# A decoder layer on eight cores: reordering the work ahead of the attention tiles, with more fillers and some loads on ScalarE's queue

## What was changed

The routing weights and constants leave first_sb for a load of their own; that load, the second half of chunk 0 and the self values' weights go out on ACT's queue, in place of SP's. Chunk 3 is loaded ahead of the cross query weights. ACT runs one exponential on a constant before its first wait. The two fillings of keep_warm at the start are 14 matmuls (12 before) and, new, 6 more after the routing product. GpSimd takes the high part of chunk 0's first half over from ACT. 16 pieces, not 12, are made ahead of the first tile; pieces 11 to 13 stand between the self attention's projection and the turning of its normed rows, pieces 14 and 15 on either side of the cross queries. Of the 12 cycles, four make 1 piece and eight make 2. The up weights' magnitudes are taken ahead of the cycles, and the self values and cross queries are each copied by two engines out of two banks. The ternary, finish and late-row steps move by a cycle or more. The arithmetic stays the same.

```diff
-BEFORE = 12
-LATE = (2,) * CYCLES
-
-
-UP_MAGNITUDES = (0, 0, 2, 2)
-DOWN_MAGNITUDES = (0, 0, 1, 1)
-HIGHS = {3: 1, 4: 4, 5: 6}
-LOWS = {3: 2, 4: 5, 5: 7}
+BEFORE = 16
+LATE = (2, 1, 1, 2, 2, 1, 1, 2, 2, 2, 2, 2)
+
+
+DOWN_MAGNITUDES = (0, 1, 1, 2)
+HIGHS = {4: 2, 5: 6}
+LOWS = {3: 0, 4: 3, 5: 7}
 SUMS_AT = 3
-TERNARY_AT = (3, 4, 4, 5, 6, 6, 9, 10)
-FINISH_AT = (8, 9)
-LATE_ROWS_AT = 10
-
-
-WARM_FIRST, WARM_OUT, WARM_NORM = 12, 3, 23
+TERNARY_AT = (4, 5, 5, 6, 6, 9, 9, 10)
+FINISH_AT = (7, 8)
+LATE_ROWS_AT = 3
+GAIN_AT = 8
+
+
+WARM_FIRST, WARM_LOAD, WARM_OUT, WARM_NORM = 14, 6, 3, 23
...
-F_QK, F_R, F_KC = KD * 128, KD * 512, KD * 544
-F_ALL = F_KC + K_ALL
+K_ID, K_DH, K_COS, K_SIN = 0, 128, 144, 160
+C_BQ2, C_BK2, C_BV2, C_BR, C_RS = 176, 178, 180, 182, 183
+C_HALF, C_BQ2H = 184, 186
+K_ALL = 188
+
+F_QK, F_ALL = KD * 128, KD * 512
...
+        consts_sb = sb("consts_sb", [128, KD * 32 + K_ALL])
+        w1r = consts_sb[:, 0:KD * 32].rearrange("p (k n) -> p k n", k=KD)
+        kc = consts_sb[:, KD * 32:KD * 32 + K_ALL]
         ident = kc[:, K_ID:K_ID + 128]
-        d8 = kc[:, K_D8:K_D8 + 8]
         d2 = kc[:, C_HALF:C_HALF + 2]
-        dj = kc[:, K_DJ:K_DJ + 2]
...
             sp.dma_start(first_sb[:, :], first).then_inc(first_in, 16)
             sp.dma_start(half0[:, :], values_0).then_inc(half_in[0], 16)
-            sp.dma_start(half1[:, :, :], ctx_0b).then_inc(half_in[1], 16)
             sp.dma_start(wk_raw[:, :], w_k).then_inc(wk_in, 16)
             chunk(1)
-            sp.dma_start(wv1[:, :, :], w_v1).then_inc(wv1_in, 16)
             chunk(2)
             sp.dma_start(wo[:, :, :], w_o).then_inc(wo_in, 16)
             sp.dma_start(xt[:, :], x).then_inc(x_in, 16)
             sp.dma_start(re[:, :], rows_early[R_BO1:R_BO1 + D].partition_broadcast(128)).then_inc(re_in, 16)
+            chunk(3)
             sp.dma_start(wq2[:, :, :], w_q2).then_inc(wq2_in, 16)
             sp.dma_start(mski[:, :], mask).then_inc(mask_in, 16)
             sp.dma_start(up_raw[:, :], w_up).then_inc(up_in, 16)
             sp.dma_start(down_raw[:, :], w_down).then_inc(down_in, 16)
-            chunk(3)
             chunk(4)
...
+            def queries_keys():
+
+                te.wait_ge(first_in, 16)
+                for k in range(KD):
+                    te.matmul(S[2][:, 0:384], xTt[:, k, :], w1[:, k, :], start=k == 0, stop=False)
+                te.wait_ge(set_ones, 1)
+                te.wait_ge(brow_in, 16)
+                te.matmul(S[2][:, 0:384], ones[0:1, :], brow[0:1, 0:384], start=False, stop=True).then_inc(qk_ready, 1)
+
             def route():
-                te.wait_ge(first_in, 16)
+                te.wait_ge(consts_in, 16)
                 for b in range(B):
                     for k in range(KD):
                         mm = te.matmul(S[3][32 * b:32 * b + 32, 0:SLOT], w1r[:, k, :],
                                        xTt[:, k, SLOT * b:SLOT * b + SLOT], start=k == 0, stop=k == KD - 1)
                 mm.then_inc(route_ready, 1)
-
-            def queries_keys():
-
-                for k in range(KD):
-                    te.matmul(S[2][:, 0:384], xTt[:, k, :], w1[:, k, :], start=k == 0, stop=False)
-                te.wait_ge(set_ones, 1)
-                te.wait_ge(brow_in, 16)
-                te.matmul(S[2][:, 0:384], ones[0:1, :], brow[0:1, 0:384], start=False, stop=True).then_inc(qk_ready, 1)
...
-                    for k in range(KD):
+                    for k in range(KD + 1):
                         for j in range(2):
-                            te.matmul(S[3][SLOT * j:SLOT * j + SLOT, 128 + 128 * b:256 + 128 * b],
-                                      xTt[:, k, SLOT * b:SLOT * b + SLOT], wv1[:, k, :], start=k == 0, stop=False)
-                    for j in range(2):
-                        mm = te.matmul(S[3][SLOT * j:SLOT * j + SLOT, 128 + 128 * b:256 + 128 * b],
-                                       ones[0:1, 0:SLOT], brow[0:1, R_BV1:R_BO1], start=False, stop=True)
+                            o = S[3 - j][SLOT * j:SLOT * j + SLOT, 128 * b:128 * b + 128]
+                            if k < KD:
+                                te.matmul(o, xTt[:, k, SLOT * b:SLOT * b + SLOT], wv1[:, k, :], start=k == 0, stop=False)
+                            else:
+                                mm = te.matmul(o, ones[0:1, 0:SLOT], brow[0:1, R_BV1:R_BO1], start=False, stop=True)
...
-                te.wait_ge(vbd_ready, 2)
+                for j in range(2):
+                    te.wait_ge(vbd_ready[j], 1)
...
-                        mm = te.matmul(S[3][:, 128 * j:128 * j + 128], wq2[:, k, 128 * j:128 * j + 128],
+                        mm = te.matmul(S[3 - 3 * j][:, 0:128], wq2[:, k, 128 * j:128 * j + 128],
                                        x1T[:, k, :], start=k == 0, stop=k == KD - 1)
-                mm.then_inc(q2_ready, 1)
...
+            queries_keys()
             route()
-            queries_keys()
+            keep_warm(S[0], WARM_LOAD)
             parts(0, 2, (0,))
             turn_queries_keys()
-            parts(0, 2, (1,))
             parts(2, 4, (0,))
+            parts(0, 4, (1,))
             self_scores()
             parts(0, 2, (2,))
-            parts(2, 4, (1,))
             parts(4, 6, (0,))
+            parts(2, 4, (2,))
             masks()
-            parts(2, 4, (2,))
             parts(4, 6, (1, 2))
-            parts(6, 8, range(2))
+            parts(6, 8, range(3))
             self_values()
             turn_exponentials()
             parts(8, 10, range(2))
             self_products()
-            parts(6, 8, (2,))
             turn_reciprocals()
             parts(8, 10, (2,))
+            pieces(10, 11)
             self_project()
-            pieces(10, 11)
+            pieces(11, 14)
             turn_rows()
-            pieces(11, BEFORE)
+            pieces(14, 15)
             cross_queries()
+            pieces(15, BEFORE)
...
-            def first_high(h):
-
-                se.wait_ge(half_in[h], 16)
-                se.copy(chi[:, 0, h, :, :], c0_raw[h]).then_inc(chi0_ready[h], 1)
+            def self_values(j):
+
+                rows_j = slice(SLOT * j, SLOT * j + SLOT)
+                se.wait_ge(set_zero, 4)
+                se.wait_ge(v1_ready, 1)
+                se.copy(vbd[rows_j, :, :, HD * j:HD * j + HD].rearrange("p b g d -> p (b g) d"),
+                        S[3 - j][rows_j, 0:D].rearrange("p (h d) -> p h d", d=HD)).then_inc(vbd_ready[j], 1)
...
             se.dma_start(brow[:, :], rows_early[0:R_BO1].partition_broadcast(1)).then_inc(brow_in, 16)
+            se.dma_start(consts_sb[:, :], consts).then_inc(consts_in, 16)
+            se.dma_start(half1[:, :, :], ctx_0b).then_inc(half_in[1], 16)
+            se.dma_start(wv1[:, :, :], w_v1).then_inc(wv1_in, 16)
+            se.wait_ge(set_ones, 2)
+            se.activation(table[:, :], neg_half[:, :], ACT.Exp)
             se.wait_ge(set_cols, 1)
             se.wait_ge(route_ready, 1)
             se.activation(er[:, :], S[3][0:SLOT, 0:SLOT], ACT.Exp, bias=nbr[0:SLOT, :], scale=-1.0).then_inc(er_ready, 1)
-            first_high(0)
             split_weights(0)
+            se.wait_ge(half_in[1], 16)
+            se.copy(chi[:, 0, 1, :, :], c0_raw[1]).then_inc(chi0_ready[1], 1)
             se.wait_ge(qT_ready, 1)
             se.copy(qT[:, :, :].rearrange("p j n -> p (j n)"), S[0][:, 0:256]).then_inc(qT_copied, 1)
-            first_high(1)
-            take_pieces(0, 2)
             split_weights(1)
             split_high(1)
-            take_pieces(2, 4)
+            take_pieces(0, 4)
+            split_high(2)
             self_exponentials(0)
+            take_pieces(4, 5)
             self_exponentials(1)
-            take_pieces(4, 6)
+            take_pieces(5, 6)
+            self_values(1)
             for h, copied in enumerate((pTa_copied, pTb_copied)):
                 se.wait_ge(pT_ready, h + 1)
                 se.copy(pT[:, 4 * h:4 * h + 4, :].rearrange("p g n -> p (g n)"), S[h]).then_inc(copied, 1)
+            take_pieces(6, 8)
             se.wait_ge(recT_ready, 1)
             se.copy(recT[:, :], S[2][:, 0:D]).then_inc(recT_copied, 1)
-            split_high(2)
-            take_pieces(6, 11)
+            take_pieces(8, 10)
+            split_high(3)
+            take_pieces(10, 11)
+            for part in range(2):
+                magnitudes(part)
+            take_pieces(11, 13)
+            magnitudes(2)
+            take_pieces(13, 14)
             se.wait_ge(x1T_ready, 1)
             se.copy(x1T[:, :, :].rearrange("p j n -> p (j n)"), S[2][:, 0:256]).then_inc(x1T_copied, 1)
-            take_pieces(11, BEFORE)
+            magnitudes(3)
+            take_pieces(14, 15)
+            src = S[0][:, 0:128].rearrange("p (b q) -> p b q", b=B)[:, :, 0:SEQ]
+            se.wait_ge(q2_ready, 2)
+            for e in range(2):
+                se.activation(qbd[:, :, 1, e, :], src, ACT.Identity, bias=kc[:, C_BQ2H + e:C_BQ2H + e + 1],
```

(84 more changed lines are left out.)

## The program it belongs to

```python
# x (16, 56, 256), ctx_2048 (16, 1500, 256), mask (16, 1500); 16 heads of 16
x = layernorm(x + self_attention(x))      # top-k routing mask, 8 kv heads, RoPE
q, k, v = x @ Wq.T + bq, ctx @ Wk.T + bk, ctx @ Wv.T + bv
scores = clip(q @ k.T / 4, -50, 50)
scores = where(mask > 0.5, scores, -50)
delta = rs * ((softmax(scores) @ v) @ Wo.T + bo)
x = layernorm(x + layernorm(delta) * ln_gamma + ln_beta)
x = layernorm(x + ffn(x))                 # ternary weights (round(w / mean|w|)), quantized input, silu
```

## The kernel as it stood

| what | before |
| --- | --- |
| device time, median of 3 runs | 111.52 us (110.48 to 112.91) |
| profiled execution | 110.81 us |
| span of its slowest core (core 7) | 109.0 us |
| PE busy | 93.5 us (86%) |
| DVE busy | 63.3 us (58%) |
| ACT busy | 57.9 us (53%) |
| exponentials of the tiles (ACT, P<-SC) | 25 of 1067 ns |
| load of first_sb | 645.0 KB, 6.1 us from issue to landing |
| load of half (first half chunk, value weights) | 506.0 KB, 7.7 us |
| PE waits for DVE's qbd, ahead of the first tile | 1.5 us |
| PE waits for DVE's x, the normed rows | 1.4 us |

### One profiled run, no edit

How to read it: one execution, slowest core, us unless ns; L and a number is a source line. 1 busy time by engine, 2 the same in 40 slices (tenths; PEclk the granted TensorE clock), 3 DMA queues, 4 the chain that set the end, 5 groups by cost and what they waited for, 6 DMA issues and landing times.

```text
span 109.0 us, 3675 instructions; the slowest of 8 cores (106.7 to 109.0 us)
## 1 busy us (share of the span) xinstructions
PE 93.5 (86%) x1615; PEld 72.4 (66%) x1615; DVE 63.3 (58%) x154; ACT 57.9 (53%) x98; POOL 15.5 (14%) x21
## 2 busy tenths in 40 slices
PE   6977599999984689989999999999979998996900
PEld 2332487788763477889899887989859975434900
DVE  4006930575384308268467999568583946695761
ACT  0026308273263239999959976976838742006500
POOL 8332234050002180000000000000000000260010
PEclk9999755999999999999999999999999999999998
DMA  1989999964926000000000000000000000000001
GB/s 52 242 194 311 293 271 335 351 253 107 334 91 191 0 0 0 6 6 0 9 0 6 0 6 6 0 6 0 6 0 6 6 0 0 0 0 6 0 0 42
DMA packets 2879, 8.55 MB, mean 78 GB/s; under 512 B 447, under 2 KB 1071, under 8 KB 2608
## 3 DMA queue, kind: packets, MB, share of 16 engines
q1 hardware_dynamic: 2792, 8.26, 25.0%
q10 hardware_dynamic: 72, 0.06, 0.2%
HBM read 8.20 MB, written 0.11 MB: 76 GB/s over the span
## 4 chain that ended last, share of the span: by engine, by line
PE 54%; ACT 12%; issue 12%; DVE 10%; DMA 6%; POOL 3%; POOLq 1%; DVEq 0%; ACTq 0%
PE SC L611 14%; PE SC L646 10%; PE SC L616 9%; PE A L669 8%; DMA first_sb<-in_first 6%; ACT P L839 5%; PE A L616 3%; POOL small L933 2%; ACT chi L815 1%; ACT kst L799 1%; PE A L611 1%; DVE qbd L999 1%; ACT L845 1%; ACT wup L822 1%; PE SC L513 1%
## 5 line engine op out<-in xcount | busy, mean ns | idle before, releaser
L839 ACT ACTIVATE P<-SC,mbias,mscale 125x896 f32<-125x896 f32 (+1 forms) x25 | 25.3, 1067 | 7.7 <-PE SC L646 7.7
L1125 DVE TENSOR_SCALAR P<-P 125x896 f32<-125x896 f32 (+1 forms) x25 | 15.2, 608 | 14.8 <-ACT P L839 14.8
L646 PE MATMUL SC<-qbd,kst 32*125 32x112 f32 x384 | 13.7, 278 | 2.9 <-DVE qbd L999 1.5
L646 PEld LDWEIGHTS SC<-qbd,kst 32*125 32x125 f32 x384 | 11.6, 183 | 5.2 <-issue 3.3
L669 PE MATMUL A<-P,v 125*32 125x56 f32 x768 | 12.2, 214 | 0.3 <-ACT v L802 0.3
L693 PE MATMUL SC<-warm_w 128*128 128x512 bf16 x38 | 11.0, 451 | 1.1 <-DVE warm_w L1002 1.1
L669 PEld LDWEIGHTS A<-P,v 125*32 125x32 f32 x768 | 10.4, 110 | 1.6 <-issue 0.4
L933 POOL TENSOR_TENSOR small<-small,neg_half 128x1 f32<-128x1 f32 x4 | 2.2, 553 | 61.4 <-DVE small L1185 53.8
L616 PE MATMUL SC<-wv_hi,chi 128*125 128x256 f32 x40 | 8.6, 305 | 0.6 <-ACT wv_hi L785 0.6
L802 ACT COPY v<-SC 125x256 f32<-125x256 f32 x20 | 7.1, 378 | 3.8 <-PE SC L616 3.4
L693 PEld LDWEIGHTS SC<-warm_w 128*128 128x128 bf16 x38 | 4.2, 113 | 6.7 <-issue 2.8
(11 more groups left out here) (190 smaller groups left out, 143.6 us busy)
## 6 DMA issues: line engine op xcount, KB each, us to landing
craw<-in_ctx_in SPq DMA_DIRECT2D x5, 500.0 KB, 9.0
up_raw<-in_w_up SPq DMA_DIRECT2D x1, 1024.0 KB, 12.0
down_raw<-in_w_down SPq DMA_DIRECT2D x1, 1024.0 KB, 14.8
first_sb<-in_first SPq DMA_DIRECT2D x1, 645.0 KB, 6.1
rl<-in_rows_late SPq DMA_DIRECT2D x1, 640.0 KB, 6.7
wo<-in_w_o SPq DMA_DIRECT2D x2, 256.0 KB, 8.4
half<-in_values SPq DMA_DIRECT2D x1, 506.0 KB, 7.7
wk_raw<-in_w_k SPq DMA_DIRECT2D x1, 256.0 KB, 8.6
```

Source lines behind the costliest of these rows:

```text
L646: mm = te.matmul(S[rg][0:CT, n:n + PAIR], kst[b][rows_g, r, CT * (i + h):CT * (i + h) + CT], qbd[rows_g, b, r, :, :], start=h == r == 0, s ...
L839: se.activation(o[:, g, :], S4[0:CT, g, n:n + HQ], ACT.Exp, bias=mbias[:, t:t + 1], scale=mscale[:, t:t + 1]).then_inc(p2_exp, 1)
L1125: ve.tensor_scalar(part, part, EXP_MAX, EXP_MIN, ALU.min, ALU.max).then_inc(p2_clip, 1)
```

## Expected

TensorE was taken to bound the kernel, busy 41.60 of 42.80 us in the cycles. Savings 3.2 + 0.5 + 2.9 - 1.1 = 5.5 us, plus about 1 from magnitudes, gave 105.0 us, range 102.2 to 108.2.

## Timing with the edit

Run time went down by 4.6%.

The changed kernel takes 105.6 us (median; 105.45 to 105.72) against 111.0 us for the kernel before: a ratio of 0.9537, 95% interval 0.946 to 0.9613, 5 us less. The profiled execution took 105.72 us, its slowest core (core 6) 103.9 us.

The account below looks back on a forecast made before the run.

Parts of the forecast that it names:

- the first cause named: First half, 12.00 to 19.70 us: granted clock only 0.56 with TensorE busy 7.29 us; fillers keeping it up save 3.2 us.
- the 1.1 us held back for stalls and the longer filling: Subtracted from the savings: 0.6 us for stalls in the cycles, 0.5 for longer filling and GpSimd's slower cast at the start.
- The clock gives back 3.2 us: 12.00 to 19.70 us: TensorE's 7.29 us of work takes about 4.1 at full clock, so fillers return some 3.2.
- the longer filling costs part of 0.5: At the start: 0.5 us allowed as cost for the longer filling and GpSimd's slower cast together.
- Four pieces of 4.55 us go into holes of 2.91 us and save 2.9: Two key and two value pieces leave the cycles for TensorE's holes between 30.50 and 38.57 us; 2.9 us saved.
- the 1.64 that the forecast implies: Front before the first tile: 4.55 us of pieces enter a stretch with 2.91 us of TensorE holes.
- The early table load saves 0.5: After the routing product: an early exponential hides the table load's 1.28 us on the chain; 0.5 counted because other work overlaps.
- its rival: Start: second-queue loads delay first operands, TensorE idles, low clock stays, costing 8 us; near 116 us; slower given 0.04.
- The cycles stay TensorE's, with 0.6 us of stalls: Cycles of tiles: TensorE's about 3.5 us stays just above the serial path, 1.07 + 2.13; 0.6 us allowed for stalls.
- The magnitudes leave the cycles, 1 us: First cycles: magnitudes that leave them save about 1 us, added to the 5.5 us sum.
- The way to be slower: late operands and a low clock, near 116 us: Start and first half: second-queue loads delay operands, low clock stays despite fillers, costing 8 us; slower given 0.04.

## Looking back

### Why the prediction was right

The forecast was 105.0 us within 102.2 to 108.2; 105.6 us was measured (0.9537 of the kernel before). The time is right, and so is the first cause named, but the terms of its sum are not all of their size. That it came within 0.6 us is in part luck: the clock, the pieces and the magnitudes were together about 3 us too large, and 1.5 us that nobody had counted, with the 1.1 us held back for stalls and the longer filling, made up for most of that.

The main cause of the 5 us: TensorE's clock and idle time in the first half were won back, and the time freed there was filled with work out of the cycles. In three steps, each measured: fillers alone in the old kernel, which hold the clock at 1.00 from 12 to 20 us where it was 0.56, bring it to 0.9829 (1.9 us); the new order, loads and early magnitudes, with 12 pieces ahead and the clock held, to 0.9651 (1.9 us more); 16 pieces in place of 12 to 0.9537 (107.26 to 105.6 us: 1.7 by the medians, 1.3 by the ratios).

- *The clock gives back 3.2 us, the longer filling costs part of 0.5.* The mechanism was right, the size too large: the fillers alone brought 1.9 us. From TensorE's first product on loaded operands to the first tile, the old kernel took 31.7 to 32.0 us on the cores with the longest dip and 29.74 on the one without; with the fillers added every core took 29.70 to 29.74. So the dip cost 2.0 to 2.2 us, and the longer filling 0.3. The matmuls of 12 to 20 us do run in the shorter time, but TensorE also waits for other engines on this way.
- *Four pieces of 4.55 us go into holes of 2.91 us and save 2.9.* Mis-sized, and tied to conditions that the forecast did not see. With the clock held the pieces alone are worth 1.3 to 1.7 us: the front grows by 1.83 (35.42 to 37.25), close to the 1.64 that the forecast implies, but the cycles fall by 3.25 (49.15 to 45.90) and not by 4.55. Made alone in the old kernel the same move was worth nothing (0.9936, interval 0.9842 to 1.003): 2.31 us more in the front against 2.33 less in the cycles, where TensorE now waited 2.2 us for exponentials that stood behind ACT's other work, the magnitudes among it. Left out of the new kernel it cost 4.0 us (109.63; 3.4 by the ratios), since the holes left open let the clock fall to half on six cores; with plain fillers in these holes 2.4 us of that (2.1) came back.
- *The early table load saves 0.5.* Not separated from the rest. In the old kernel the load's 1.28 us lay on the chain that ended last; in the new one the table was in place by 4.5 us, and the chain no longer ran over the routing exponential (at 10.07 us, 8.66 before) but over the second half of chunk 0, which landed 10.0 us after its issue on the second queue. With the three loads back on the first queue it landed after 7.6 us and the kernel took 105.17 us. That 0.4 us was a cost which the forecast counted only in its rival, as a much worse one.
- *The cycles stay TensorE's, with 0.6 us of stalls.* Right: a cycle with one key piece takes 3.55 us and one with two value pieces 3.60, TensorE is busy 44.02 of 45.90 us there, and its idle time is 0.69 us longer than with 12 pieces ahead and the clock held.
- *The magnitudes leave the cycles, 1 us.* About half at most: with 12 pieces ahead and the clock held, the cycles took 49.15 to 49.21 us, against 49.70 before, and other steps had moved within them too.
- *Nothing was counted for the new order itself.* With the clock held in both, it moved the slowest core's first tile from 36.88 to 35.42 us, 1.5 us. Which of its parts (queries ahead of routing, the cast on GpSimd, the copies split between two engines, the early table) carries how much was not tried.
- *The way to be slower: late operands and a low clock, near 116 us.* Operands did come late, but the clock stayed at 1.00 on all cores up to the last tile. Without the fillers it did fall on four cores: 105.90 and 105.92 us in two executions, only 0.3 more, but 109.5 in two others, where one core ran far behind the rest for a reason that is not shown.

### What to carry to other kernels

A low granted clock can cost less than the shorter matmuls suggest where a chain over several engines runs beside them (here 2.0 to 2.2 us, not 3.2), and work moved out of a full stage is worth what that stage loses less what the other stage grows by (here 3.25 less 1.83 us, for pieces of 4.55). Size both by the first tile's start, not by busy time, and count that start from the first product on loaded operands, since the first loads and fillers end at a different time on each core. Work put into idle TensorE time can be worth more as a filler than as work, so to judge a reordering, run it once with plain fillers in the same holes. Moving work onto a stage also needs the other engines' room: the same pieces gained nothing in the old kernel, where another engine's side work still stood in the cycles.

### What the runs showed that was not expected

- In the changed kernel with 12 pieces ahead in place of 16, holes of 1.17, 0.55 and 0.96 us within 4.99 us, in which TensorE worked 2.31 us, stood on all eight cores just ahead of the first tile. Six of them lost the clock there (on core 5 the mean is 0.56 over the next 6.7 us, between its two levels, 2.4 and 1.2 GHz, mostly at the lower), and two of the same run did not. In the kernel before, holes in the same place (5.16 us busy of 8.07) left the clock at 1.00.
- A 126 KB load took 8.2 us on the second queue beside a loaded first one, and 3.8 us on the first, right behind the operands' load.
- Kernels whose clock holds at the start repeat closely: 105.45 to 105.72, 109.13 to 109.47 and 107.16 to 107.34 us, while the runs of the kernel before spread by 2.7 us (110.18 to 112.91).
